# Transformer block: the transpose of the row maxima becomes a job of its own in the rotating PSUM job banks

**Profile.** The page is one execution under the profiler, slowest core; times in us unless marked ns, Lnnn a source line. Parts: engine busy times, 40 slices in busy tenths (PEclk is TensorE's granted clock), DMA queues, the critical chain, the costliest instruction groups (busy, mean ns, idle before and its releaser), DMA issues.

```text
span 665.3 us, 21461 instructions
## 1 busy us (share of the span) xinstructions
PE 609.0 (92%) x7312; PEld 419.8 (63%) x7312; DVE 594.0 (89%) x1949; ACT 552.6 (83%) x1107; POOL 457.5 (69%) x521
## 2 busy tenths in 40 slices
PE   2468999999999999999999999999999999999784
PEld 1125676677757776677766776677767776677452
DVE  5787999999989999999999999999999999889732
ACT  3238898889989898889988899889988899789771
POOL 3005697758876697658876598658876598668871
PEclk9669999999999999999999999999999999999996
DMA  9442443244323443344334343343334343433100
GB/s 256 99 95 50 97 95 80 69 97 114 83 66 93 96 105 77 79 96 97 84 80 97 89 101 76 90 98 90 85 84 97 81 102 77 96 90 95 28 1 17
DMA packets 67597, 58.28 MB, mean 88 GB/s; under 512 B 8608, under 2 KB 67104, under 8 KB 67488
## 3 DMA queue, kind: packets, MB, share of 16 engines
q1 hardware_dynamic: 67488, 56.91, 35.7%
HBM read 4.32 MB, written 2.10 MB: 10 GB/s over the span
## 4 chain that ended last, share of the span: by engine, by line
DVE 46%; PE 39%; issue 7%; SPq 3%; POOL 2%; ACT 1%; DMA 0%; DVEq 0%; POOLq 0%; ACTq 0%
DVE approx L634 14%; PE job L731 13%; PE score L731 10%; PE y L731 8%; DVE qk L604 5%; DVE y L661 4%; PE approx L731 4%; DVE mx L634 4%; DVE v_lo L598 4%; DVE yT L607 4%; DVE p_lo L654 3%; DVE mx L641 3%; PE job L766 2%; SPq L294 1%; SPq L310 1%
## 5 line engine op out<-in xcount | busy, mean ns | idle before, releaser
L398 POOL TENSOR_TENSOR p_lo<-p,p_hi 128x512 f16<-128x512 f32 x256 | 308.1, 1208 | 141.9 <-ACT p_hi L486 141.9
L634 DVE CUSTOM_DVE_ANT_0 approx<-approx,maskb 128x512 f32<-128x512 f32 (+3 forms) x512 | 242.6, 506 | 24.3 <-PE approx L731 22.1
L479 ACT ACTIVATE p<-score 128x512 f32<-128x512 f32 x320 | 194.1, 607 | 55.3 <-PE score L731 50.7
L731 PE MATMUL score<-stack 128*128 128x512 f16 (+7 forms) x1024 | 223.2, 302 | 0.5 <-ACT p L479 0.4
L486 ACT ACTIVATE p_hi<-p 128x512 f16<-128x512 f32 x320 | 205.9, 644 | 1.7
L731 PE MATMUL y<-v_hi,p_hi 128*128 128x65 f16 x1280 | 149.8, 195 | 6.2 <-POOL p_lo L398 4.2
L731 PE MATMUL y<-v_lo,p_hi 128*128 128x64 f16 x1280 | 150.0, 194 | 0.0
L731 PE MATMUL y<-v_hi,p_lo 128*128 128x65 f16 x1280 | 149.9, 193 | 0.0
L731 PEld LDWEIGHTS y<-v_hi,p_hi 128*128 128x128 f16 x1280 | 120.1, 98 | 25.7 <-POOL p_lo L398 6.0
L731 PE MATMUL approx<-stack 128*128 128x512 f16 (+3 forms) x512 | 123.2, 303 | 9.6 <-DMA stack<-qk 6.2
L731 PEld LDWEIGHTS y<-v_lo,p_hi 128*128 128x128 f16 x1280 | 118.7, 98 | 8.0
(11 more groups left out here) (78 smaller groups left out, 968.5 us busy)
## 6 DMA issues: line engine op xcount, KB each, us to landing
stack<-qk SPq DMA_DIRECT2D x384, 128.0 KB, 2.4
xs<-x_dram SPq DMA_DIRECT2D x8, 256.0 KB, 5.7
out_dram<-res SPq DMA_DIRECT2D x8, 256.0 KB, 2.6
stack<-mrow SPq DMA_DIRECT2D x64, 2.0 KB
w_raw<-wqT_dram SPq DMA_DIRECT2D x1, 512.0 KB, 3.8
w_raw<-wkT_dram SPq DMA_DIRECT2D x1, 512.0 KB, 6.3
w_raw<-wvT_dram SPq DMA_DIRECT2D x1, 512.0 KB, 7.1
w_raw<-wo_dram SPq DMA_DIRECT2D x1, 512.0 KB, 8.5
```

The lines of the kernel that those rows point to most:

```text
L398: pool.tensor_tensor(p_lo[:, p % 2, s], p32[:, p % 2, s], p_hi[:, p % 2, s], ALU.subtract).then_inc(p_lo_pool, 1)
L479: nc.scalar.activation(p32[:, p % 2, c * 512:(c + 1) * 512], score_bank[(CH * p + c) % 2][:, :], ACT.Exp, scale=SCALE).then_inc(exp_done, 1)
L634: last = V.tensor_tensor_reduce(src[:, at:at + w], src[:, at:at + w], maskb[:, T - w:T], 1.0, LOWEST, ALU.add, ALU.max, mx[:, b, h * TT + ...
L731: return nc.tensor.matmul(o, l, r, start=start, stop=stop)
```

**Timings so far.**

| | before |
|---|---|
| median of 3 runs | 665.25 us (664.42 to 668.27) |
| profiled execution, its own time | 667.12 us |
| span of the profile | 665.3 us |
| PE busy | 609.0 us (92%) |
| DVE busy | 594.0 us (89%) |
| ACT busy | 552.6 us (83%) |
| POOL busy | 457.5 us (69%) |
| chain that ended last, largest shares | DVE 46%, PE 39%, issue 7% |

**Reference program.**

```python
x = L0_attn_x                                  # (8, 512, 128) float32
xn = _layernorm(x, axis=-1)
# attention
q, k, v = (einsum('ntc,hdc->nhtd', xn, w) for w in (w_q, w_k, w_v))
a = einsum('nhtd,nhsd->nhts', q, k) / sqrt(64)
a = softmax(where(causal, -inf, a), axis=3)
y = einsum('nhts,nhsd->nthd', a, v).reshape(n, t, -1) @ w_o
# per-feature MLP
s = einsum('btd,dm->btm', xn, Win) + bin_
g = einsum('btmh,mh->btm', relu(s[..., None] * W1 + b1), W2) + b2
x = x + y + einsum('btm,md->btd', g, Wout) + bout
```

**Patch.** The transposition of the maxima becomes a job of kind "M". It stands in place 1 of each slot, ahead of the V or output job of that place, and takes the float32 maxima in a tile padded to 128 columns. VectorE no longer writes `mx16`; it scales while it copies eight rows of the job bank to `mrow`. On the DMA queue the low part of the K and Q stack is issued after the maxima's row.

```diff
+        if place == 1 and not (last and slot + 2 >= PAIRS):
+            found.append(("M", slot + 2))
...
-    PROLOGUE = [("X", 0), ("Q", 0), ("K", 0), ("Q", 1), ("K", 1), ("Q", 2), ("K", 2), ("Q", 3), ("K", 3),
+    PROLOGUE = [("X", 0), ("Q", 0), ("K", 0), ("Q", 1), ("K", 1), ("Q", 2), ("K", 2), ("M", 0), ("Q", 3), ("K", 3), ("M", 1),
                 ("V", 0), ("V", 1), ("V", 2), ("V", 3), ("Q", 4)]
-    APPROX_READ = [("K", 1), ("K", 2), ("V", 1)]
+    APPROX_READ = [("K", 1), ("M", 0), ("V", 1)]
...
-        mx = sb("mx", [P, 2, 2 * TT], f32)
-        mx16 = sb("mx16", [P, 2, 2 * TT], f16)
+        mx = sb("mx", [P, 2, P], f32)
...
# DVE, read()
+                elif kind == "M":
+                    if positive(PAIRS * n + which - 1):
+                        dve.wait_ge(mrow_in[(which - 2) % SB], 16 * uses(n, which - 2))
+                    V.tensor_scalar(mrow[:, which % 2, :], src[0:2 * TT, 0:P], -1 / MSC, LIFT / MSC, ALU.mult, ALU.add).then_inc(job_read, 1)
# DVE, maxes()
-                if c == CH - 1:
-                    dve.wait_ge(max_done, CH * g + CH)
-
-                    V.tensor_scalar(mx16[:, b, :], mx[:, b, :], -1 / MSC, LIFT / MSC, ALU.mult, ALU.add).then_inc(mx16_done, 1)
-            def max_rows(n, p):
-                g = PAIRS * n + p
-                dve.wait_ge(turned, g + 1)
...
-                V.tensor_copy(mrow[:, p % 2, :], turned_to(p)).then_inc(mrow_done, 1)
# PE, job()
+                elif kind == "M":
+                    g = PAIRS * n + which
...
+                    pe.wait_ge(max_done, CH * (g + 1))
+                    last = nc.tensor.transpose(dst[:, 0:P], mx[:, which % 2, :], id32[:, :])
# PE, approx() and body()
-                if c == 1 and positive(g):
-                    pe.wait_ge(mrow_done, g)
-            def turn_maxima(g, p):
-                pe.wait_ge(mx16_done, g + 1)
-                nc.tensor.transpose(turned_to(p), mx16[:, p % 2, :], id16[:, :]).then_inc(turned, 1)
...
-                        if c == 0 and not (last and slot + 2 >= PAIRS):
-                            turn_maxima(PAIRS * n + slot + 2, slot + 2)
# SP, body()
+                            if kind == "M":
+                                maxima(PAIRS * n + which, which, k + 1)
...
+                        if c == 1:
+                            for kind, which, k, h, _ in table[slot, 0]:
+                                if kind == "K":
+                                    stack_low(PAIRS * n + which, which, k + 1)
```

More of the change, by code:

```diff
@@ L223, in transformer_block @@
         y_bank = [pb("y0"), pb("y1")]
-        def turned_to(p):
-            return approx_bank[(CH * p + CH - 1) % 2][0:2 * TT, 0:P // 2].bitcast(f16)
         x_in = [sem(f"x_in{n}") for n in range(NB)]
@@ L246, in transformer_block @@
         max_done = sem("max_done")
-        mx16_done = sem("mx16_done")
-        turned = sem("turned")
-        mrow_done = sem("mrow_done")
         score_done = sem("score_done")
@@ L310, in _, with stack_high @@
                 sp.dma_start(to, source).then_inc(w_in_ffn, 16)
-            def stack_up(g, p, high, done):
+            def stack_high(g, p, high, done):
                 b, s = p % 2, p % SB
@@ L325, in stack_up, with stack_low @@
                     sp.dma_start(stack[D:P, s, K_ST:Q_ST + 1, h, :], qk[r, b, KH:QL + 1:3, :]).then_inc(st_in[s][h], 16)
+            def stack_low(g, p, done):
+                b, s = p % 2, p % SB
                 sp.wait_ge(job_read, done)
@@ L330, in stack_up, with maxima @@
                     sp.dma_start(stack[0:D, s, Q_MX:K_MX + 1, h, :], qk[r, b, QH:KL + 1, :]).then_inc(mx_in[s], 16)
-            def maxima(g, p):
-                sp.wait_ge(mrow_done, g + 1)
+            def maxima(g, p, done):
+                sp.wait_ge(job_read, done)
                 sp.sem_inc(sp_on, 1)
@@ L344, in prologue @@
                     if kind == "K":
-                        if which >= 2:
-                            maxima(which - 2, which - 2)
-                        stack_up(which, which, h + 1, k + 1)
+                        stack_high(which, which, h + 1, k + 1)
+                        stack_low(which, which, k + 1)
+                    if kind == "M":
+                        maxima(which, which, k + 1)
             def body(n, first, last):
@@ L352, in body @@
                 for slot in range(PAIRS):
-                    if not (last and slot + 2 >= PAIRS):
-                        maxima(PAIRS * n + slot + 2, slot + 2)
                     for c in range(CH):
@@ L357, in body @@
                             if kind == "K":
-                                stack_up(PAIRS * n + which, which, h + 1, k + 1)
+                                stack_high(PAIRS * n + which, which, h + 1, k + 1)
+                            if kind == "M":
+                                maxima(PAIRS * n + which, which, k + 1)
                             if kind == "R":
@@ L389, in _ @@
             pool.memset(wout[:, :, :], 0.0).then_inc(consts, 1)
-            pool.wait_ge(consts, 12)
+            pool.memset(mx[:, :, 2 * TT:P], 0.0).then_inc(consts, 1)
+            pool.wait_ge(consts, 13)
             pool.memset(stack[D:D + 1, :, K_MX, :, :], MSC).then_inc(consts, 1)
@@ L637, in maxes @@
                 last.then_inc(max_done, 1)
-                if c == CH - 1:
-                    dve.wait_ge(max_done, CH * g + CH)
-                    V.tensor_scalar(mx16[:, b, :], mx[:, b, :], -1 / MSC, LIFT / MSC, ALU.mult, ALU.add).then_inc(mx16_done, 1)
-            def max_rows(n, p):
-                g = PAIRS * n + p
-                dve.wait_ge(turned, g + 1)
-                if positive(g - 1):
-                    dve.wait_ge(mrow_in[(p - 2) % SB], 16 * uses(n, p - 2))
-                V.tensor_copy(mrow[:, p % 2, :], turned_to(p)).then_inc(mrow_done, 1)
             def p_low(g, p, c):
@@ L682, in prologue @@
                             maxes(p, p, c)
-                        if p < 2:
-                            max_rows(0, p)
                         if p == 1:
@@ L701, in body @@
                             p_low(PAIRS * n + slot, slot, CH - 1)
-                        if c == 0 and not (last and slot + 2 >= PAIRS):
-                            max_rows(n, slot + 2)
                         if c == 0 and not (first and slot == 0):
@@ L778, in job @@
                             last = mm(dst[:, half * HALF:(half + 1) * HALF], wout[:, half, :], fg[:, :], False, half == 1)
+                elif kind == "M":
+                    g = PAIRS * n + which
+                    if g == 0:
+                        pe.wait_ge(consts, 14)
+                    pe.wait_ge(max_done, CH * (g + 1))
+                    last = nc.tensor.transpose(dst[:, 0:P], mx[:, which % 2, :], id32[:, :])
                 elif kind == "R":
@@ L862, in prologue @@
                     if j[:2] == ("V", 1):
-                        pe.wait_ge(consts, 13)
+                        pe.wait_ge(consts, 14)
                         for c in range(2):
@@ L869, in prologue @@
                             approx(0, p, c)
-                        if p < 2:
-                            turn_maxima(p, p)
                 for c in range(2, CH):
```

**Outcome.** Change in run time: +14.2%.

The kernel after the change takes 760.71 us (median of 4 runs, 757.53 to 761.59), beside 666.0 us for the kernel before (median of 4 runs, 664.42 to 668.27). The ratio is 1.1417, 95% interval 1.1395 to 1.1439. The profiled execution took 760.29 us; its span is 758.5 us.

A forecast was written before the change was run, and what follows sets the result against it. TensorE was taken to issue without a gap except at the turn, VectorE to have almost no idle time. Per batch 10.6 us added and 5 removed, +42 us over 7.5 batches, gave 702 us, 677 to 720 in 8 of 10 cases.

The forecast's parts named there:

- The stall at the V or output job: Place 1 on TensorE: the job waits until VectorE has read K of place 0, 0.8 us in every slot.
- The stall in place 2: Place 2's job, in six of eight slots, waits for M's read behind a maximum and p_lo: 0.7 us more.
- Slot 1: No term of its own: the 0.8 us stall of every slot, with no normalisations counted ahead of K's read.
- The gain: At the turn of the maxima TensorE gets back about 0.6 us per slot, 5 us per batch.
- The sum: 6.4 + 4.2 = 10.6 us added per batch and 5 removed; +42 us over 7.5 batches of steady state.
- The way to the other side: VectorE, freed of the scaling, finishes both reads in time; only about 5 us per batch gained, 630 us; faster 0.09.

**Why the prediction was right on the cause and too small in size.**

**The main cause.** The change made the kernel slower because M, the short job that turns the maxima, took a turn in the rotation of the two job banks. Each job waits until VectorE has read the job two before it. With M in between, the V or output job of place 1 (the second of the five places of a slot) waits for the read of K, issued just before it, and no longer for Q. The job of place 2 waits for M's read, which on VectorE stands behind a maximum and p_lo (the low-order half of the exponentiated scores). TensorE, whose only regular wait before was at the turn, 14.6 us in all, now waits 64.8 us for K's read and 29.3 us for M's. With M in the same place and the same arithmetic, but in a bank outside the rotation, the kernel took 673.99 us in place of 760.71 us. With the arithmetic of the change alone it took 648.29 us. Adding nothing but the wait for K to the kernel before took it from 665.15 to 783.03 us. That is more than the whole change costs, as the wait at the turn stayed and TensorE's clock fell more often.

The prediction said slower, 702 us with 677 to 720, and named this cause. The time was 760.71 us, so the mechanism was right and the sum was wrong. It had about 80 us added by the rotation and 38 us removed at the turn. Measured, the arithmetic alone removed 17 us, and the rest of the change added 112 us. By terms:

**The stall at the V or output job was forecast at 0.8 us in every slot.** In the slot read it is 1.05 us (V could start at 404.74 and started at 405.79). VectorE ended K's read 1.86 us after the approximate scores of place 0 were issued, as forecast (1.8), but TensorE was there after 0.87 us and not 1.0. Over eight slots that is 2 us per batch.

**The stall in place 2 was forecast at 0.7 us in six of eight slots.** It is 0.83 us (407.59 to 408.42). With nothing added but the waits for K's read and for p_lo, the slots with two V jobs took 0.65 us more than with the wait for K's read alone.

**Slot 1 was priced like the others: the normalisations ahead of K's read were put at nothing, and this cost most.** Four normalisations of together 1.67 us stand on VectorE ahead of K's read there. Before, the output job behind them started without a gap; now they are in its wait, which becomes 2.34 us. Behind that stall TensorE's granted clock fell in five of six full batches, to 0.50, its 1.2 GHz level, for over 2 us of the output job. The slot rose from 10.28 to 14.9 us where it fell, and to 13.38 us in the one batch where it did not. With the normalisations behind K's read the kernel took 741.6 us and the slot 11.8 us: 19 us less, 17 of them in this slot. The Trainium skill says, in "TensorE: Matmul & The Clock Gate", section "What's actually happening", that the array's clock is gated by how busy TensorE has been lately, with a half-rate and a full-rate state and none between. The windows at 0.50 and 1.00 agree; those at 0.72 and 0.93 are means over 2 us in which the clock changed.

**The gain was forecast at 0.6 us per slot, 5 us per batch; this failed too, in the other direction.** It is 2.5 us per batch (75.3 to 72.8 with the arithmetic alone), 17 us in all. The forecast took one slot, and the mean wait of the weight load, 0.63 us, for all. The weight load is issued ahead of its matmul, and its wait overstates what TensorE lost. In four of eight slots the matmul of the turn did not wait at all. Two turns of the kernel before on TensorE, then the scaling ahead of each on VectorE:

```profile
318.20 0.22 PE L804 MATMUL approx<-id,mx 128*8 128x128 f16 x1
...
336.93 0.22 PE L804 MATMUL approx<-id,mx 128*8 128x128 f16 x1 [0.32 <-DVE mx L641]
```

```profile
317.85 0.23 DVE L641 TENSOR_SCALAR mx<-mx 128x8 f16<-128x8 f32 x1
...
335.96 0.92 DVE L641 TENSOR_SCALAR mx<-mx 128x8 f16<-128x8 f32 x1
```

Where the scaling was short there were only 0.1 us to gain, and where it was long about 0.6 us, as forecast.

**The sum.** Forecast were 10.6 us added and 5 removed per batch. From the traces it is 8 x 1.05 + 6 x 0.83 = 13.4, 3.1 more in slot 1, and 2.5 removed, which makes 14.0; the slots' own lengths give 88.7 - 75.3 = 13.4 us. The forecast counted 7.5 batches; with 13.4 us each, seven account for the 94 us.

**The way to the other side**, in which VectorE runs so far ahead that both reads are done in time, did not come. VectorE can't take the maximum of place 0 before TensorE has made its scores, and K's read stands behind that maximum. In the slot read the scores are shown as done at 404.03, and the maximum and the read take 1.42 us together (404.31 to 405.73). So even a VectorE that stood waiting for them would have ended the read at about 405.45, an estimate from these rows, 0.7 us after the V job could start.

**What to carry to other kernels.**

In a ring of n buffers the wait of each user is for the reader n users back, so inserting a short user changes the waits of all behind it: list for each job which read it waits for, before and after, and where that read stands in its engine's program. Put a small intermediate where a buffer is free at that moment rather than in a ring of two that the bottleneck depends on. When a new wait makes an engine's program order matter, price each slot for what else stands ahead of the awaited instruction there, and allow for TensorE's clock to fall behind a new stall of one or two microseconds. It fell behind some of them here and not behind others, at about 1.5 us each time. When a wait is to be gained back, look at it in every slot, and at the matmul's wait and not at the weight load's.

**What the runs showed of the hardware.**

The scaling of the maxima, eight columns from SBUF to SBUF, took 171 ns at best and 967 ns at worst before the change. Every one of the 64 executions that took over 180 ns began while a GpSimd instruction was running, and ended 0.02 to 0.03 us after it. In the settled batches the scaling took 0.59 us or more in four of eight slots, and these are the slots in which TensorE then idled at the turn. A timeline of before, first VectorE, then GpSimd:

```profile
421.16 0.96 DVE L641 TENSOR_SCALAR mx<-mx 128x8 f16<-128x8 f32 x1
```

```profile
420.94 1.16 POOL L398 TENSOR_TENSOR p_lo<-p,p_hi 128x512 f16<-128x512 f32 x1
```

The one ends at 422.12, the other at 422.10. The scaled copy out of PSUM, which the change has in its place, never stretches (min, median, max in ns, in the kernel after):

```profile
L615 DVE TENSOR_SCALAR mrow<-job x64: 271/272/279, 33.4 to 725.0; 8x128 f16<-8x128 f32 x64
```

The Trainium skill states in "SBUF — State Buffer", section "Who interferes with whom", that of a VectorE instruction in a two-port mode and a GpSimd instruction the one issued first keeps the other out for its whole length, and that `tensor_scalar` can run in such a mode. The traces agree with it in these ends; which mode the instruction ran in no run here shows, so the cause is argued and not shown.

The half clock is worth some 1.6 us each time: slots with an output job lasted 11.45 us at the full clock and 13.1 us with the stretch at 0.50, in the run with the K wait alone. In that run the fall came behind a stall of 1.34 us in some batches and not in others. With both waits the output job of slot 1 kept the full clock behind a stall of 2.32 us in all its settled batches, and after the change the clock fell behind 2.34 us in five batches of six. So the length of the stall alone does not tell whether the clock falls.
